# A selective-scan block with a routed layer: the opening put in another order, the jobs of every chunk at other units, and the last chunk's blocks interleaved

**Profile.** The page is one execution under the profiler, slowest core; times in us unless marked ns, Lnnn a source line. Parts: engine busy times, 40 slices in busy tenths (PEclk is TensorE's granted clock), DMA queues, the critical chain, the costliest instruction groups (busy, mean ns, idle before and its releaser), DMA issues.

```text
span 2183.3 us, 37749 instructions
## 1 busy us (share of the span) xinstructions
PE 2003.4 (92%) x12100; PEld 1472.3 (67%) x12101; DVE 1738.2 (80%) x2459; ACT 1786.4 (82%) x2879; POOL 1684.7 (77%) x949
## 2 busy tenths in 40 slices
PE   6689999999999999999999999999999997857997
PEld 3367777777777777676777677777777776744664
DVE  4378888888888788888888888888888888864765
ACT  1688888888898898899888888888898888834664
POOL 2478696978888797979797979788888979753765
PEclk9789999999999899999999999999999999987998
DMA  2111111111111111111111121111121112212231
GB/s 68 45 35 49 40 44 40 44 59 45 59 44 62 42 57 48 59 45 46 49 47 59 47 60 44 59 44 60 44 59 35 59 35 64 88 42 71 93 101 48
DMA packets 75871, 116.78 MB, mean 53 GB/s; under 512 B 12901, under 2 KB 38001, under 8 KB 75393
## 3 DMA queue, kind: packets, MB, share of 16 engines
q1 hardware_dynamic: 67442, 97.61, 14.5%
q0 software_dynamic: 8240, 16.81, 2.4%
HBM read 100.72 MB, written 20.99 MB: 56 GB/s over the span
## 4 chain that ended last, share of the span: by engine, by line
POOL 51%; issue 35%; PE 6%; DVE 3%; DMA 2%; ACT 1%; POOLq 0%; SPq 0%; DVEq 0%; ACTq 0%
POOL hb L536 34%; POOL dt L494 3%; POOL spt L500 3%; POOL out L613 2%; DMA hb<-x_rows,row 2%; POOL ob L513 2%; POOL state L529 2%; POOL rstd L477 1%; POOL ob L505 1%; POOL ob L517 1%; POOL ob L523 1%; DVE hb L1100 1%; PE y L1017 1%; DVE stats L1279 1%; PE turn L846 1%
## 5 line engine op out<-in xcount | busy, mean ns | idle before, releaser
L536 POOL TENSOR_TENSOR hb<-hb,cc 128x2048 f32<-128x2048 f32 x255 | 1161.2, 4554 | 90.1 <-DVE hb L1100 74.5
L1100 DVE TENSOR_TENSOR_SCAN hb<-dA,state,bx 128x512 f32<-128x512 f32 x768 | 968.1, 1272 | 193.9 <-PE bx L896 184.2
L686 ACT ACTIVATE dA<-dt,neg_a 128x512 f32<-128x512 f32 x1024 | 734.8, 718 | 178.8 <-DVE hb L1100 176.3
L896 PEld LDWEIGHTS bx<-params,v 128*128 128x128 f32 x4096 | 486.6, 142 | 453.5 <-issue 277.0
L695 ACT ACTIVATE v<-uT,bT 128x512 f32<-128x512 f32 x1024 | 727.0, 710 | 0.0
L896 PE MATMUL bx<-params,v 128*128 128x128 f32 x4096 | 634.7, 278 | 65.0 <-ACT v L695 36.1
L911 PE MATMUL y<-params,hb 128*128 128x128 f32 x4080 | 607.6, 275 | 3.5 <-POOL hb L536 3.5
L911 PEld LDWEIGHTS y<-params,hb 128*128 128x128 f32 x4080 | 482.3, 143 | 4.0 <-POOL hb L536 4.0
L1100 DVE TENSOR_TENSOR_SCAN hb<-dA,bx 128x512 f32<-128x512 f32 x256 | 308.8, 1214 | 84.1 <-PE bx L896 77.3
L846 PE MATMUL turn<-xr,conv_diag 128*128 128x512 f32 x512 | 261.5, 598 | 0.0
L529 POOL COPY state<-hb 128x4 f32<-128x4 f32 x192 | 36.5, 190 | 232.9 <-DVE hb L1100 231.2
(11 more groups left out here) (154 smaller groups left out, 2075.2 us busy)
## 6 DMA issues: line engine op xcount, KB each, us to landing
cc<-c_scratch SPq DMA_DIRECT2D x256, 256.0 KB, 3.1
xf<-in_x SPq DMA_DIRECT2D x17, 512.0 KB, 3.9
xb<-in_x SPq DMA_DIRECT2D x15, 512.0 KB, 5.2
x_rows<-ob SPq DMA_DIRECT2D x15, 512.0 KB, 3.5
xc<-in_ffn_w SPq DMA_DIRECT2D x1, 2048.0 KB
out<-dt,row POOLq DMA_INDIRECT x92, 2.4
w_in<-in_in_w SPq DMA_DIRECT2D x1, 1024.0 KB, 8.7
w_out<-in_out_w SPq DMA_DIRECT2D x1, 512.0 KB, 6.7
```

Source lines behind the costliest of these rows:

```text
L536: nc.gpsimd.tensor_tensor(hb[:, g % HB], hb[:, g % HB], cc[:, j % NCC:j % NCC + 1, :].broadcast_to([P, ND, T]), ALU.mult).then_inc(hc_done, 1)
L686: nc.scalar.activation(dA[:, unit % NDA, :], dt[c % 2][:, d, :], ACT.Exp, scale=neg_a[:, d, g:g + 1]).then_inc(da_done, 1)
L896: last = nc.tensor.transpose(bx[unit % 2][:, P * m:P * (m + 1)], v[j % NV][:, m, P * d:P * (d + 1)], eye[:])
L1100: nc.vector.tensor_tensor_scan(hb[:, g % HB, n % ND, :], dA[:, unit % NDA, :], bx[unit % 2][:], state[:, n:n + 1] if c % PER else 0.0, ALU ...
```

**Timings so far.**

| what | value |
|---|---|
| measured time, median of 3 runs (lowest to highest) | 2187.08 us (2183.44 to 2213.38) |
| the profiled execution's own time | 2185.07 us |
| its span in the trace | 2183.3 us |
| granted TensorE clock, mean over the span | 0.968 of full speed |
| TensorE (PE) busy | 2003.4 us, 92% |
| ScalarE (ACT) busy | 1786.4 us, 82% |
| VectorE (DVE) busy | 1738.2 us, 80% |
| GpSimd (POOL) busy | 1684.7 us, 77% |

**Reference program.**

```python
def attn(x):                                    # a Mamba block; x is 4 x 2048 x 256
    xr, z = split(x @ in_proj_w.T)              # 512 inner channels each
    xc = silu(causal_conv(xr, conv_w, 4 taps) + conv_b)
    dt_in, B, C = split(xc @ x_proj_w.T, [16, 32])
    dt = softplus(dt_in @ dt_proj_w.T + dt_proj_b)
    h[t] = exp(dt * A) * h[t-1] + dt * B * xc   # 512 channels x 16 states, along t
    y = (h * C).sum(states) + xc * D
    out = (y * silu(z)) @ out_proj_w.T
    return layernorm(out + x) * ln_w + ln_b

def ffn(x):                                     # position s picks one of 8 experts
    idx = argmax(position_code @ sign(tile_sigs).T, axis=-1)
    return x[s] @ W[idx[s]].T + b[idx[s]]

x = x + layernorm(attn(layernorm(x)))
x = x + layernorm(ffn(layernorm(x)))
```

**Patch.** The pieces, the ways out, the late sums, the norm statistics and applications, GpSimd's steps and the two softplus steps stand at other units or groups. One job changes its place in the cycle over the two banks. In the opening the loads have semaphores of their own; the routing scores are split around the first transposes; chunk 0's D and U jobs go to PSUM banks of their own; VectorE instead of GpSimd makes chunk 0's dt and u, each in one instruction, and its first v; and the 16 indirect writes of the routing table, which GpSimd issued ahead of chunk 0, are issued one behind each group of chunk 0. At the end the four blocks of the last chunk are interleaved two deep, the second norm's application moves to ScalarE and the residual to GpSimd, and the wait for the older store (`x1_stored`) moves from ahead of the first gate to that application. The diff, cut to its core:

```diff
-CYCLE = ["C0", "C1", "C2", "C3", "Y0", "Y1", "XP", "Y2", "BT", "D0", "D1", "D2", "D3", "Y3", "O0", "O1",
-         "T0", "T1", "Z0", "Z1", "Z2", "Z3", "X0", "X1", "X2", "X3", "U0", "U1", "U2", "U3"]
+CYCLE = ["C0", "C1", "C2", "C3", "Y0", "Y1", "XP", "Y2", "BT", "D0", "D1", "D2", "D3", "Y3", "O0", "O1", "T0", "T1",
+         "Z0", "Z1", "Z2", "Z3", "X0", "X1", "X2", "U0", "X3", "U1", "U2", "U3"]
 NTURN = 2
 
 PIECES = {
-    0: [("C1", 0, 1)], 1: [("C1", 1, 1)], 2: [("C1", 2, 1)], 3: [("C1", 3, 1)],
-    4: [("C2", 0, 1)], 5: [("C2", 1, 1)], 6: [("C2", 2, 1)], 7: [("C2", 3, 1)],
-    8: [("C3", 0, 1)], 9: [("C3", 1, 1)], 10: [("C3", 2, 1)], 11: [("C3", 3, 1)],
-    15: [("Y0", 0, -1)], 16: [("Y1", 0, -1)],
-    18: [("XP", 0, 1)], 19: [("XP", 1, 1)], 20: [("XP", 2, 1)], 21: [("XP", 3, 1)],
-    22: [("Y2", 0, -1)], 24: [("BT", 0, 1)], 25: [("D0", 0, 1)], 26: [("D1", 0, 1)], 27: [("D2", 0, 1)],
-    28: [("D3", 0, 1)], 29: [("Y3", 0, -1)],
-    30: [("O0", 0, -1)], 31: [("O0", 1, -1)], 32: [("O0", 2, -1)], 33: [("O0", 3, -1)],
-    34: [("O1", 0, -1)], 35: [("O1", 1, -1)], 36: [("O1", 2, -1)], 37: [("O1", 3, -1)],
-    38: [("T0", 0, 2)], 39: [("T1", 0, 2)],
-    40: [("Z0", 0, 0)], 41: [("Z0", 1, 0)], 42: [("Z1", 0, 0)], 43: [("Z1", 1, 0)],
-    44: [("Z2", 0, 0)], 45: [("Z2", 1, 0)], 46: [("Z3", 0, 0)], 47: [("Z3", 1, 0)],
-    48: [("X0", 0, 2)], 49: [("X0", 1, 2)], 50: [("X1", 0, 2)], 51: [("X1", 1, 2)],
-    52: [("X2", 0, 2)], 53: [("X2", 1, 2)], 54: [("X3", 0, 2)], 55: [("X3", 1, 2)],
-    56: [("U0", 0, 1)], 57: [("U1", 0, 1)], 58: [("U2", 0, 1)], 59: [("U3", 0, 1)],
-    60: [("C0", 0, 2)], 61: [("C0", 1, 2)], 62: [("C0", 2, 2)], 63: [("C0", 3, 2)],
-}
+    0: [("C1", 0, 1)], 2: [("C1", 1, 1), ("C1", 2, 1)], 3: [("C1", 3, 1)], 5: [("C2", 0, 1), ("C2", 1, 1)],
+    7: [("C2", 2, 1)], 9: [("C2", 3, 1), ("C3", 0, 1)], 11: [("C3", 1, 1), ("C3", 2, 1), ("C3", 3, 1)],
+    14: [("Y0", 0, -1)], 17: [("Y1", 0, -1)], 18: [("XP", 0, 1)], 19: [("XP", 1, 1)], 22: [("XP", 2, 1)],
+    23: [("XP", 3, 1)], 25: [("Y2", 0, -1), ("BT", 0, 1), ("D0", 0, 1)], 26: [("D1", 0, 1)],
+    28: [("D2", 0, 1), ("D3", 0, 1)], 30: [("Y3", 0, -1)],
+    34: [("O0", 0, -1), ("O0", 1, -1), ("O0", 2, -1), ("O0", 3, -1), ("O1", 0, -1)],
+    36: [("O1", 1, -1), ("O1", 2, -1)], 37: [("O1", 3, -1), ("T0", 0, 2)], 38: [("T1", 0, 2)],
+    39: [("Z0", 0, 0), ("Z0", 1, 0), ("Z1", 0, 0), ("Z1", 1, 0)], 42: [("Z2", 0, 0)], 44: [("Z2", 1, 0)],
+    47: [("Z3", 0, 0), ("Z3", 1, 0)], 49: [("X0", 0, 2)], 50: [("X0", 1, 2)], 51: [("X1", 0, 2)], 52: [("X1", 1, 2)],
+    53: [("X2", 0, 2), ("X2", 1, 2)], 55: [("U0", 0, 1), ("X3", 0, 2)], 57: [("X3", 1, 2)],
+    58: [("U1", 0, 1), ("U2", 0, 1)], 61: [("U3", 0, 1), ("C0", 0, 2), ("C0", 1, 2), ("C0", 2, 2)], 62: [("C0", 3, 2)]}
 N_PIECES = {"T": 1, "X": 2, "C": 4, "P": 4, "B": 1, "D": 1, "Y": 1, "O": 4, "Z": 2, "U": 1}
 
-SKIP = {11: 0, 12: 1, 13: 2, 14: 3}
-SUM_LATE = {14: (0, 1), 15: (2, 3), 16: (4, 5), 17: (6, 7)}
+SKIP = {
+    11: 0, 12: 1, 13: 2, 14: 3}
+SUM_LATE = {
+    15: (0, 1, 2, 3, 4), 17: (5, 6, 7, 8), 20: (9, 10), 21: (11,)}
 LAG = 10
 
 
-DVE_OUT = {3: [("C0", 1)], 7: [("C1", 1)], 11: [("C2", 1)], 15: [("C3", 1)],
-           17: [("Y0", -1)], 18: [("Y1", -1)], 22: [("XP", 1)], 24: [("Y2", -1)], 25: [("BT", 1)],
-           26: [("D0", 1)], 27: [("D1", 1)], 28: [("D2", 1)], 29: [("D3", 1)], 31: [("Y3", -1)],
-           39: [("T0", 2)], 40: [("T1", 2)], 43: [("Z0", 0)], 45: [("Z1", 0)], 47: [("Z2", 0)], 49: [("Z3", 0)],
-           50: [("X0", 2)], 52: [("X1", 2)], 54: [("X2", 2)], 56: [("X3", 2)]}
-Y_OUT = {10: (0, 1), 11: (2, 3)}
-ACT_OUT = {1: [("C0", 1)], 5: [("C1", 1)], 9: [("C2", 1)], 13: [("C3", 1)],
-           26: [("D0", 1)], 27: [("D1", 1)], 28: [("D2", 1)], 29: [("D3", 1)],
-           35: [("O0", -1)], 39: [("O1", -1)], 42: [("Z0", 0)], 44: [("Z1", 0)], 46: [("Z2", 0)], 48: [("Z3", 0)],
-           57: [("U0", 1)], 58: [("U1", 1)], 59: [("U2", 1)], 60: [("U3", 1)]}
-
-STATS = {41: [(1, 0), (1, 1)], 42: [(1, 2), (1, 3)], 44: [(0, 0), (0, 1)], 45: [(0, 2), (0, 3)],
-         46: [(2, 0), (2, 1)], 47: [(2, 2), (2, 3)]}
-APPLY = {6: [(0, 0)], 7: [(0, 1)], 10: [(0, 2)], 11: [(0, 3)], 54: [(2, 0), (2, 1)], 55: [(2, 2), (2, 3)]}
+DVE_OUT = {
+    3: [("C0", 1)], 9: [("C1", 1)], 12: [("C2", 1)], 15: [("Y0", -1)], 17: [("C3", 1)], 23: [("Y1", -1)],
+    24: [("XP", 1)], 25: [("Y2", -1)], 26: [("BT", 1), ("D0", 1)], 27: [("D1", 1)], 29: [("D2", 1), ("D3", 1)],
+    33: [("Y3", -1)], 38: [("T0", 2)], 39: [("T1", 2)], 41: [("Z0", 0)], 46: [("Z1", 0)], 48: [("Z2", 0)],
+    50: [("Z3", 0)], 52: [("X0", 2)], 54: [("X1", 2), ("X2", 2)], 58: [("X3", 2)]}
+Y_OUT = {
+    10: (0, 1, 2), 13: (3,)}
+ACT_OUT = {
+    0: [("C0", 1)], 7: [("C1", 1)], 9: [("C2", 1)], 11: [("C3", 1)], 27: [("D0", 1)], 28: [("D1", 1)],
+    30: [("D2", 1), ("D3", 1)], 35: [("O0", -1)], 36: [("O1", -1)], 40: [("Z0", 0), ("Z1", 0)], 44: [("Z2", 0)],
+    47: [("Z3", 0)], 57: [("U0", 1)], 59: [("U1", 1), ("U2", 1)], 62: [("U3", 1)]}
+
+STATS = {
+    37: [(2, 3), (2, 0)], 38: [(1, 0), (1, 3), (1, 2)], 40: [(1, 1), (0, 2), (0, 3)], 42: [(0, 1)], 44: [(2, 2)],
+    45: [(0, 0)], 46: [(2, 1)]}
+APPLY = {
+    1: [(0, 2)], 3: [(0, 0)], 17: [(0, 3)], 18: [(0, 1)], 53: [(2, 1)], 54: [(2, 3)], 55: [(2, 2)], 63: [(2, 0)]}
+
+
+
+POOL_AT = {"x1_0": 4, "x1_1": 4, "halo": 3, "log_0": 9, "log_1": 9, "u_0": 9, "u_1": 9, "root": 12, "scale": 13,
+           "weight": 13, "bias": 15}
+AGGR_AT, SP_EXP, SP_LOG = 51, 32, 35
...
+        def bank(job, k):
+
+            if k == 0 and job[0] == "D":
+                return (y[2], y[3], bx[0], bx[1])[index(job)]
+            if k == 0 and job[0] == "U":
+                return y[index(job)]
+            return turn[bank_of(job)]
...
-                             (pos_i, rows_in)):
+            sp.dma_start(params[:], params_in).then_inc(params_loaded, 16)
+            for dst, src in ((sig_sb, sigs), (code_sb, code)):
+                sp.dma_start(dst, src).then_inc(code_loaded, 16)
+            sp.dma_start(w_in[:], in_w).then_inc(in_loaded, 16)
+            for dst, src in ((route_in_sb, route_in), (norow, norow_in), (pos_i, rows_in)):
...
             for c in range(NCH):
+                if c == 2:
+                    sp.wait_ge(table_set, 16 * PJ)
+                    sp.dma_start(tile_row[:], slots.rearrange("(k p) a -> p (k a)", p=P),
+                                 allow_slow_non_contiguous=True).then_inc(table_read, 16)
...
+                for half in range(2):
+                    if g == POOL_AT[f"log_{half}"] and c + 1 < NCH:
+                        add_log(c + 1, 2 * half)
+                        add_log(c + 1, 2 * half + 1)
+                for half in range(2):
+                    if g == POOL_AT[f"u_{half}"] and c + 1 < NCH:
+                        times_x(c + 1, 2 * half)
+                        times_x(c + 1, 2 * half + 1)
...
             pool.wait_ge(weights_set, 1)
             root(0)
-            pool.wait_ge(table_clear, 16)
-            pool.wait_ge(tile_exp_set, 1)
-            for j in range(PJ):
+            root(1)
+            halo(1)
+            root(2)
+
+            def fill_table(j):
+                pool.wait_ge(table_clear, 16)
+                pool.wait_ge(tile_exp_set, 1)
                 nc.gpsimd.indirect_dma_start(
                     out=slots, out_offset=bass.IndirectOffsetOnAxis(ap=slot_i[:, j:j + 1], axis=0),
                     in_=pos_i[:, j:j + 1], in_offset=None,
                     bounds_check=NTILE * P - 1, oob_is_err=False).then_inc(table_set, 16)
-            root(1)
-            halo(1)
-            for d in range(ND):
-                add_log(0, d)
-            for d in range(ND):
-                times_x(0, d)
-            root(2)
...
+                    if c == 0:
+                        fill_table(g)
...
+            pool.wait_ge(xf_loaded, 16 * (NCH + 1))
+            for m in range(NT):
+                pool.wait_ge(end_normed, m + 1)
+                nc.gpsimd.tensor_tensor(ob[END % 2][:, m], ob[END % 2][:, m], xf[:, m], ALU.add).then_inc(end_x1, 1)
...
+                    if k == 1:
+                        act.wait_ge(table_set, 16 * PJ)
...
-                act.wait_ge(dt_done, ND * (c + 1))
+                act.wait_ge(dt_done, ND * c + d + 1)
...
+            nc.scalar.activation(first[:], eye[:, 0:1], ACT.Exp)
+            act.wait_ge(neg_a_set, 1)
+            for unit in range(LEAD):
+                decay(unit)
...
+            def end_norm2(m):
+
+                act.wait_ge(end_rstd, m + 1)
+                act.wait_ge(x1_stored, 16 * (END - 1))
+                nc.scalar.activation(ob[END % 2][:, m], end_h[m], ACT.Identity, bias=end_off(m),
+                                     scale=end_rs[1](m)).then_inc(end_normed, 1)
 
             act.wait_ge(end_eps, 1)
             nc.scalar.activation(warm, eye[:, 0:1], ACT.Sqrt)
             for m in range(NT):
                 end_out(m)
-            for m in range(NT):
```

(149 more changed lines are left out.)

78 lines of the change are left out of this document (38 added, 40 removed).

**Effect.** The edit saved 2.7% of the run time.

The kernel after takes 2126.75 us (median of 10 runs, 2118.34 to 2143.68) against 2188.49 us before (10 runs in the same comparison, 2176.24 to 2214.09). The ratio is 0.9729, 95% interval 0.969 to 0.9769. Ratios are formed from fast executions alone (an execution over 1.5% above the fastest of its kernel is left out), so they differ a little from the quotients of the medians. The profiled execution took 2116.54 us, its span is 2114.7 us.

What follows compares the result with a forecast made beforehand. TensorE, busy 109 of 113 us, was taken to bound the chunks, with only its idle stretches and tails to win. 2187 - 27 + 3 - 15 - 24 = 2124 us, range 2080 to 2160.

Steps and rivals of the forecast that it cites:

- Chunks: Middle of the run: only TensorE's idle stretches and pipelined groups' tails can be won; 1.5 us off each chunk, minus 24 us.
- Bunches of pieces where ScalarE is held by the softplus: In the chunks: pieces put there fill TensorE's idle time; part of the 1.5 us taken off each chunk.
- Units without pieces, and GpSimd's full group: In the chunks: starved scans and delayed sums cost 4 us more per chunk, giving 2212 us; slower by over 2%, chance 0.04.
- Opening: Before the first scan: moved writes, own banks, earlier loads, dt and u on VectorE; first scan near 66 us, minus 27.
- The 16 writes inside chunk 0: Chunk 0: table writes of about 1.3 us each land on GpSimd, which has free time there; plus 3 us.
- End: After the last scan: VectorE's 10.29 us store wait and one-after-another blocks go mostly off the path; minus 15 us.

**Why the prediction was right, and which of its steps were not.**

The forecast was 2124 us (2080 to 2160), and 2126.75 us was measured. **The gain has two causes of about equal size. In the chunks TensorE stands idle less:** a chunk needs 108 us of TensorE in either kernel, and the new tables (the units of pieces, ways out, sums, norm and softplus steps) cut its idle time from 8.1 to 5.6 us, so that the middle chunk fell from 115.9 to 113.3 us. **Outside the chunks there is less waiting on the path:** the first scan starts 20.6 us earlier, and the first gather follows the last scan 12.6 us sooner. The new tables put into the kernel before, with its old opening and end, gave 2161.2 us, 1.5% less than that kernel. The new opening and end with the old tables gave 2160.18 us, 1.15% less. The two factors multiply to the whole, 0.973.

A part of the gain is TensorE's clock, which the forecast has no term for. From an execution's mean granted clock and its span its time at 1.2 GHz can be estimated as 2 x (1 - clock) x span. The kernel before ran 43 times beside the experiments, from 2175.91 to 2216.73 us, with 117 to 204 us at 1.2 GHz, and nearly all of this spread goes with that time: each us of it costs about 0.45 us, and 0.40 to 0.51 in every kernel tried. The medians are 162 us at 1.2 GHz before and 104 after. Put at 120 us for each, the estimated times are 2178 us before, 2154 with the new tables alone, 2150 with the new opening and end alone, and 2132 after. So 46 us are gained at the same clock, 18 to 24 of them by the tables, and some 24 of the 70 us between the medians of these executions (2196.3 and 2125.9) go with the clock. How much of that the change brings about, by leaving fewer gaps, and how much is chance, is not separated.

- **Chunks, forecast minus 24 us (1.5 us a chunk).** The mechanism was right. In the traces the size looks too small, for the chunks lost 37.8 us and the middle one 2.6 us, but about 10 us of that went with the clock. Between the kernel after with the old tables and with the new, both with 20 us at 1.2 GHz in the chunks, they lost 27.9 us, near the forecast. The profile before had shown TensorE busy 109 of 113 us and all others below 102, so only its idle time and tails could be won. The tables alone gained 1.5% of 2198 us, the median of the kernel before in that comparison, or 34 us, clock included.
- **Bunches of pieces where ScalarE is held by the softplus.** Right, but more tightly bound than said. With only the two softplus steps put back (units 31 and 32 in place of 32 and 35) the kernel after took 2159.83 us: as much as the whole set of tables had gained was gone. With the norm statistics, norm applications and GpSimd's steps old as well it took 2231.62 us, slower than the kernel before. And taken singly the moves gain nothing. With the projection's eight pieces in a bunch at units 34 to 37, and nothing else changed, the kernel before took 2221.72 us (1.7% slower), with the later softplus steps and GpSimd additions alone 2208.1 (0.8% slower), with both 2219.34 (1.4% slower), and with both and ScalarE's second copy of the projection moved up 2200.38 us, no different from the kernel before. Estimated at 120 us at 1.2 GHz, as above, these are 2189, 2190, 2182 and 2180 us against 2178, so more than half of the excess of the first and third is clock. In each of them one wait of TensorE went or shrank (19.5 us in twelve chunks ahead of the projection, for the bunch), and one of 17 to 27 us was added at the next thing that needed ScalarE. None of these moves touched the waits at units 13 and 60 (8.4 and 7.0 us in twelve chunks), of which the whole set left none at unit 13 and 2.4 us at unit 60.
- **Units without pieces, and GpSimd's full group.** Named as the way to the other side, at 4 us a chunk. The starved scans did not come: over the whole run the scans waited 212.8 us for their inputs, against 261.5 before. The late sums do wait for GpSimd now, 12.6 us in twelve chunks and 22.4 us in the whole run, where the profile before had 3.5 us in the whole run, so about 1 us a chunk of this was real.
- **Opening, forecast minus 27 us with the first scan near 66 us.** Over-sized: the first scan starts at 72.19 us, 20.6 us earlier. The largest part was named rightly. In the profile before, chunk 0's D jobs did stand behind chunk 1's late norm (7.33 us between the first two and the last two), and with the 16 table writes back ahead of chunk 1's norm, ScalarE stands idle 17.47 us and the first scan starts at 85.9 us. Some 3.5 of the 6 us that were missing lie between 62.6 us, when u is ready, and 66.08 us, when TensorE transposes it: TensorE stands first in chunk 1's X job, whose way out on VectorE is queued behind u. The rest of the 6 us was not traced to a step. The 16 writes inside chunk 0, forecast at plus 3 us, cost 3.1 (112.4 against 109.3 us).
- **End, forecast minus 15 us.** Slightly over-sized: 12.6 us came, and 12.3 to 12.9 in every pair of kernels (41.3 to 41.8 us with the old end, 28.9 or 29.0 with the new). 7.8 of them lie ahead of the gate, where VectorE had waited for the old store, 4.8 in the interleaved blocks. That wait alone was not put back, so this split rests on the two traces.

The sum came out right with some luck: in the traces the opening and the end gained 9 us less than forecast and the chunks 14 us more, and about 10 of these 14 are the clock, which was not forecast. What stays open is which of the other moves, beside those tried, carry the tables' gain. By unit, TensorE's idle time fell by 0.8 us in units 0 to 13, by 1.3 in 28 to 43 and by 0.8 in 44 to 63, and rose by 0.4 in 14 to 27, so no single place has it.

These moves depend on each other, because ScalarE was seen to do its steps in the order of the program, whatever it could have done meanwhile. In the kernel after with the two softplus steps early, ScalarE stood 5.06 us at a copy that TensorE had not filled, and all decays and inputs behind it stood too. By this the Trainium skill, page "TensorE: Matmul & The Clock Gate", section "Architectural detail: the array is 16× 32×32, not 1× 128×128", agrees: it calls ScalarE's and VectorE's queues strictly first in, first out.

**What to carry to other kernels.**

When one engine is busy 94% and its neighbours 79 to 84%, look for its idle time unit by unit, and ask for each gap who was late and what else that engine had just been held by; a gap that was closed alone reappeared here at the next thing that the late engine owed. Move pieces together with the steps of the engines beside them, and time the set, not the parts: here two steps undone cost all that the set had gained, and three moves done alone gained nothing. Compare times at the same time at the lower clock before a per cent is put down to a move. In an opening, anything issued in order ahead of a small step on the critical path (here 16 table writes, 1.28 us from one to the next, ahead of a norm) is best put behind the first useful work.

**What the runs showed of the hardware.**

A gap of TensorE cost more than its length, since the clock fell behind it in most chunks. In the kernel after with the two softplus steps early TensorE stood idle 2.50 us, and the groups behind took 0.79 and 1.06 us, against 0.60 ahead of the gap; 1.5 us of its idle time so counted stand at unit 36, right behind the gap, and are matmuls at 1.2 GHz. Between 200 and 1850 us of the span the clock of this kernel fell to 1.2 GHz 11 times, 10 of them right behind this gap of 2.4 to 2.5 us at unit 36. The kernel before with the bunch and the kernel after with the old norm steps, with gaps of the same length, fell 12 times each, 8 and 11 of them there. The five kernels with the old or the new tables whole did so 3 to 5 times.

The length of the gap does not decide it alone. The kernel before with the bunch and the late logarithm, whose longest gap is 2.0 us, fell 12 times, 6 of them behind that gap; the kernel before with the late logarithm alone has a gap of up to 2.3 us in every chunk and fell behind it twice. And most of the other falls stand at units 27 to 29, where no gap of over 0.4 us is near: 3 of 4 before, 3 of 4 after, and 7 of the 8 of the kernel before with bunch, late logarithm and the second copy moved up. The D projections, matmuls with 16 rows, stand at units 25 to 28; whether they are the reason was not tested.

In the routed layer, the same program in all kernels, the time goes with the clock as well: 214.3 us with 47 us at 1.2 GHz, 240.0 us with 103 us.

A table load on ScalarE took 1.28 us, two in each chunk. By this the Trainium skill, page "ScalarE: Activation LUTs", section "What ACT_TABLE_LOAD costs", agrees with its 1283 ns. It adds about 1380 ns of drain to each switch of the set; here the load starts 0.02 us after the copy ahead of it has ended (585.93 and 585.95 us), and the logarithm starts 1.30 us after its load does (587.25 us), so no such drain shows, and the measurement decides.
